# Two attention passes: the steps of TensorE, VectorE and ACT issued in another order

## The chip, the cores and the metric

The kernel runs on one core of a Trainium2 chip. The metric is the device time of one execution in microseconds (us). The engines are TensorE (PE in the rows), VectorE (DVE), ACT (ScalarE), GpSimd (POOL) and SyncE (SP), which issues most of the transfers. Each engine takes its own instructions in the order in which they are written; between engines only semaphores keep order.

## What is computed

Two layers run over 2048 tokens (2 sequences of 1024) of width 256: cross attention to 77 context rows, then a feed-forward part, each on the layer norm of the residual stream and added back with a gate. Cut to the attention, which is what matters here:

```python
q = (x @ Wq + bq).reshape(B, N, 16, 16)
scores = jnp.einsum('bnhd,bmhd->bhnm', q, k) * scale
attn = jax.nn.softmax(scores, axis=-1)
out = jnp.einsum('bhnm,bmhd->bnhd', attn, v).reshape(B, N, 256)
return jax.nn.relu(out @ W1 + b1) @ W2 + b2      # layer 0
return out @ Wo                                  # layer 1
...
x = x + jnp.tanh(g_xattn[0]) * xattn0(layernorm(x))
x = x + jnp.tanh(g_ffn[0]) * fp4_ffn(layernorm(x))
x = x + jnp.tanh(g_xattn[1]) * xattn1(layernorm(x))
x = x + jnp.tanh(g_ffn[1]) * top2_of_8_experts(layernorm(x))
```

## The kernel before, in words

The tokens are 16 tiles (TILES) of 128 rows. The stages follow each other with a barrier of all engines in between: preparation of keys and values, attention pass 0 (`attention(0)`, 46 to 180 us), the MLP of layer 0, the fp4 feed-forward part, attention pass 1 (`attention(1)`, 442 to 582 us), routing and experts. float32 products are made of high and low parts, three matmuls each (`three`, L1358 to L1360).

In an attention pass, x is normalised, transposed and multiplied by Wq in pairs of tiles; the rest is done tile by tile. The operations of a tile, each a small function in the part of its engine:

- VectorE: `normalise(p)` writes xn of a pair (L552); `x_low`, `q_low` take the low parts of the transposed x and of the query (L559, L566 or L569); `softmax_shift(t, h)` reduces the maxima of half h of the 16 heads and subtracts them into prob (L577, L582); `norm(t)` divides the values' sum (L591, L592); `o_low(t)` (L602); in pass 1 also `residual(t)` (L606) and `moments(t)` (L465), the statistics for the next layer norm.
- ACT: `x_high`, `q_high` (L1079, L1087), `exp(t, h)` writes exp(prob) once as float16 p_hi and once as float32 into prob (L1099, L1100), `p_out(t, g)` empties the transposed probabilities into pT (L1108), `o_high(t)` (L1118).
- GpSimd: `low_parts` writes p_lo = exp - p_hi, in two halves a tile (L989).
- TensorE: `x_transpose(p)` (L1406), `query(p)`, `scores(t, h)`, `p_transpose(t, g)` for p_hi, p_lo and the rest (L1444), `values(t)` (L1459), `o_transpose(t)` (L1466) and in pass 1 `project(t)`, the product with Wo.

prob, p_hi, p_lo, pT, attn and the parts of q exist once. PSUM banks 0 to 3 hold the scores, 4 and 5 the transposed probabilities, 6 in turn the values, the transposed output and the projection, 7 in turn x and the query. Every operation waits for the semaphore counts that its inputs and its buffer need (`att_wait`), so the order of the operations is free as long as it doesn't deadlock.

That order is written by hand in a function `step` of each engine. Step t of TensorE, for example, transposes the probabilities of tile t-1, then the output of t-2, makes the scores of t+1 and the values of t-1, and the query of the next pair last. VectorE and ACT run twelve of their steps in a loop on the engine (`Fori(0, 6)`, two steps each turn); TensorE's are written out. `aggregate(3, last=EARLY)` turns the statistics of the first 14 tiles of pass 1 into mean and variance, GpSimd makes rstd from them (`inverse_deviation`, an add and a power), and after the pass the same is done for the last two tiles; then rn, the normalised x for the routing, is made (L811).

## Time and profile before

| | |
|---|---|
| median of 3 runs | 799.55 us (798.21 to 802.42) |
| the profiled execution | 796.8 us |
| its span, first to last instruction | 795.0 us |
| PE busy | 606.7 us (76%) |
| DVE busy | 565.0 us (71%) |
| ACT busy | 368.3 us (46%) |
| POOL busy | 205.8 us (26%) |
| mean granted TensorE clock | 0.906 |

The span lies within the profiled execution's time; the rest is start and end outside the first and last instruction. Busy time counts the instructions' own time; matmuls overlap one another, so a busy PE is not PE at its peak. A row of a timeline gives the start and the length of an instruction or of a run of equal ones (x2 and so on), and in brackets how long the engine stood idle before it and whose work ended that.

### The profile page before, as it was taken

The numbers are of one execution on the slowest core, as the hardware profiler recorded it, in microseconds if no ns is written. First come the engines' busy times: TensorE is split into PE (matmuls) and PEld (weight loads), VectorE is DVE, ScalarE is ACT, GpSimd is POOL, SyncE is SP. The second block draws the span as 40 slices with busy tenths as digits, with TensorE's granted clock in tenths as the row PEclk, the third lists the DMA queues.
The fourth block names the chain that finished last, engine by engine and source line by source line (L and its number), as shares of the span: only waits on it lengthen the run. The fifth ranks groups of instructions, "written<-read, shape, count | busy, mean of one in ns | idle before, by whom it ended". The sixth has DMA issues, their size and how long they took to land.

```text
span 795.0 us, 16679 instructions
## 1 busy us (share of the span) xinstructions
PE 606.7 (76%) x5555; PEld 534.3 (67%) x5555; DVE 565.0 (71%) x1205; ACT 368.3 (46%) x905; POOL 205.8 (26%) x185
## 2 busy tenths in 40 slices
PE   4547787879934588888896599999874599999960
PEld 3237677769933377777785488888764389999950
DVE  5956766757898689999985367878747695455437
ACT  2335656563214444444443246565635355555530
POOL 3434243350020000000001133342500366555530
PEclk9999999999975599999998799999965599999995
DMA  7010000003000000000000000000059212222219
GB/s 219 1 60 1 2 2 2 2 2 110 0 1 0 0 1 0 0 0 0 0 1 1 0 2 2 2 2 2 2 177 381 73 48 80 75 81 78 77 50 307
DMA packets 27626, 36.62 MB, mean 46 GB/s; under 512 B 4024, under 2 KB 22265, under 8 KB 27438
## 3 DMA queue, kind: packets, MB, share of 16 engines
q1 hardware_dynamic: 23822, 25.56, 9.9%
q0 software_dynamic: 3744, 10.23, 4.2%
q8 instruction: 41, 0.67, 0.4%
q14 instruction: 19, 0.16, 0.1%
HBM read 26.47 MB, written 9.31 MB: 45 GB/s over the span
## 4 chain that ended last, share of the span: by engine, by line
PE 33%; DVE 22%; issue 6%; ACT 2%; DMA 1%; DVEq 1%; POOL 0%; SPq 0%; ACTq 0%; POOLq 0%
PE ps L1358 8%; PE ps L1359 7%; PE ps L1360 7%; PE ps L1459 3%; PE ps L1742 2%; DVE fhs L696 2%; DVE fh L754 2%; DVE x_sb L940 2%; DVE fha L705 1%; DVE fha L704 1%; PE ps L1684 1%; PE ps L1428 1%; DVE el_w L817 1%; PE ps L1678 1%; PE ps L1719 1%
## 5 line engine op out<-in xcount | busy, mean ns | idle before, releaser
L989 POOL TENSOR_TENSOR p_lo<-prob,p_hi 128x616 f16<-128x616 f32 x64 | 87.4, 1365 | 165.9 <-ACT prob L1100 162.4
L970 POOL TENSOR_TENSOR rstd<-mv,eps_col 128x16 f32<-128x16 f32 (+2 forms) x6 | 1.3, 209 | 272.7 <-DVE mv L471 272.7
L1108 ACT ACTIVATE pT<-ps 128x512 f32<-128x512 f32 (+1 forms) x96 | 50.7, 533 | 40.8 <-PE ps L1444 40.7
L577 DVE TENSOR_REDUCE smax<-ps 128x8 f32<-128x616 f32 x64 | 50.8, 794 | 19.0 <-PE ps L1360 12.8
L582 DVE TENSOR_TENSOR prob<-ps,smax 128x308 f32<-128x308 f32 x128 | 55.3, 474 | 7.3 <-POOL p_lo L989 3.0
L1358 PE MATMUL ps<-kbd_hi,q_hi 128*128 128x308 f32 x128 | 50.7, 396 | 10.7 <-DVE q_lo L566 9.3
L1032 POOL DMA_INDIRECT y_rows<-rn,dst_row x39 | 43.1, 1106 | 54.6 <-DVE rn L919 53.4
L460 DVE CAST ehT_hi<-ehid 128x512 fp32r<-128x512 f32 x39 | 16.7, 428 | 52.9 <-ACT ehid L1335 52.9
L1459 PE MATMUL ps<-vbd_flat,pT 128*128 128x34 bf16 (+1 forms) x1600 | 47.2, 183 | 6.0 <-ACT pT L1108 4.7
L1028 POOL DMA_INDIRECT xin<-x_rows,src_row x39 | 38.2, 979 | 52.5 <-DVE dst_row L886 40.9
L1099 ACT ACTIVATE p_hi<-prob 128x616 f16<-128x616 f32 x64 | 46.9, 733 | 9.6 <-DVE prob L582 9.4
L1459 PEld LDWEIGHTS ps<-vbd_flat,pT 128*128 128x128 f16 x1600 | 45.2, 97 | 8.9 <-ACT pT L1108 6.5
L1358 PE MATMUL ps<-wgu_hi,fxT_hi 128*128 128x352 f32 x128 | 45.0, 352 | 7.1 <-ACT fxT_lo L1219 7.1
L1321 ACT ACTIVATE eh<-ps 128x512 f32<-128x512 f32 x39 | 23.3, 597 | 57.4 <-PE ps L1360 57.3
L1358 PE MATMUL ps<-eh_w,ehT_hi 128*128 x156 | 47.1, 302 | 1.8 <-DVE ehT_lo L461 1.7
L1100 ACT ACTIVATE prob<-prob 128x616 f32<-128x616 f32 x64 | 46.8, 731 | 0.0
L1335 ACT ACTIVATE ehid<-ps,eb_now 128x128 f32<-128x128 f32 x156 | 44.4, 367 | 0.7 <-issue 0.7
L1360 PE MATMUL ps<-eh_w,ehT_lo 128*128 x156 | 43.8, 281 | 0.0
L1359 PE MATMUL ps<-el_w,ehT_hi 128*128 x156 | 43.7, 280 | 0.0
L1359 PE MATMUL ps<-wgu_lo,fxT_hi 128*128 128x352 f32 x128 | 42.3, 330 | 0.0
L1360 PE MATMUL ps<-wgu_hi,fxT_lo 128*128 128x352 f32 x128 | 42.2, 330 | 0.0
L1358 PE MATMUL ps<-wd_hi,fhT_hi 128*128 128x256 f32 x96 | 31.1, 324 | 14.4 <-ACT fhT_lo L1235 14.4
(280 smaller groups left out, 2034.1 us busy)
## 6 DMA issues: line engine op xcount, KB each, us to landing
el_w<-in_L_ffn_W_dram SPq DMA_DIRECT2D x16, 512.0 KB, 9.8
eh_w<-y_rows SPq DMA_DIRECT2D x16, 256.0 KB, 6.2
x_sb<-in_x_dram SPq DMA_DIRECT2D x4, 512.0 KB, 8.6
x_rows<-rn SPq DMA_DIRECT2D x4, 512.0 KB, 10.0
out_dram<-x_sb SPq DMA_DIRECT2D x16, 128.0 KB, 4.5
stage<-in_L_xattn_W_dram SPq DMA_DIRECT2D x2, 512.0 KB, 3.7
eb<-in_L_ffn_b_dram SPq DMA_DIRECT2D x1, 1024.0 KB, 9.4
w<-in_L_ffn_w_down_dram SPq DMA_DIRECT2D x1, 704.0 KB, 7.6
```

Source lines behind the costliest of these rows:

```text
L577: ch.link(dve.tensor_reduce(top.rearrange("p (b h) -> p b h", h=HPB), sc, AX.X, ALU.max))
L582: ins = dve.tensor_tensor(dst[:, one].rearrange("p (h m) -> p h m", m=M), sc[:, k], bcast(top[:, k * HPB:(k + 1) * HPB], 2, M), ALU.subtract)
L989: pool.tensor_tensor(p_lo[:, c], prob[:, c], p_hi[:, c], ALU.subtract).then_inc(s["lo"], 1)
L1032: pool.indirect_dma_start(y_rows, bass.IndirectOffsetOnAxis(ap=dst_row[:, j:j + 1], axis=0), ey[:, j % YRING], None) .then_inc(y_out[j % Y ...
L1099: act.activation(p_hi[:, c], prob[:, c], ACT.Exp).then_inc(s["hi"], 1)
L1100: act.activation(prob[:, c], prob[:, c], ACT.Exp).then_inc(s["exp"], 1)
L1108: act.activation(dst, ps[:, 4 + g % 2, 0:(c[g + 1] - c[g]) * P // 2], ACT.Copy).then_inc(s["pev"], 1)
L1335: ins = act.activation(ehid[:, j % 2, f], ps[:, 2 + j % 2, f * P:(f + 1) * P], ACT.Relu, bias=eb1_now[:, j % 2, f:f + 1])
L1358: pe.matmul(out, l_hi, r_hi, start=start, stop=False)
L1359: pe.matmul(out, l_hi, r_lo, start=False, stop=False)
L1360: return pe.matmul(out, l_lo, r_hi, start=False, stop=stop)
L1459: ins = pe.matmul(o, pT[:, at], vbd[:, n, b, j, part, 0:w], start=(j == 0 and i == 0), stop=(j == PT - 1 and i == 4), skip_group_check=True)
```

## The change

All three `step` functions are rewritten in one form: step k issues each operation for the tile k + d, with a distance d of its own, if that tile exists. The loops of VectorE and ACT and the hand-written first and last steps are gone, and every step is written out. The functions of the operations, their waits and the buffers are as they were. GpSimd's program is as it was too. The names and distances can be read in the new text:

```diff
@@ VectorE
-                def step(t, pair=None, query=None, back=True, front=True):
-                    if front:
+                def step(k):
+                    t = k
+                    if 0 <= t - 2 < TILES:
+                        norm(t - 2)
+                    if 0 <= t < TILES:
                         softmax_shift(t, 0)
...
+                    if 0 <= t - 2 < TILES:
+                        o_low(t - 2)
+                    if 0 <= t + 1 < TILES and t % 2:
+                        q_low((t + 1) // 2)
+                    if 0 <= t + 2 < TILES and t % 2 == 0:
+                        x_low((t + 2) // 2)
+                    if 0 <= t - 4 < TILES and n:
+                        att_wait(dve, n, "res", t - 3)
+                        moments(t - 4)
+                    if 0 <= t - 2 < TILES and n:
+                        residual(t - 2)
+                    if 0 <= t < TILES:
                         softmax_shift(t, 1)
...
+                    if 0 <= t + 4 < TILES and t % 2 == 0:
+                        normalise((t + 4) // 2)
...
-                with dve.Fori(0, 6) as i:
-                    ch.loop(i, per)
-                    step(2 * i + 2, pair=i + 2)
-                    step(2 * i + 3, query=i + 2)
...
-                if n:
-                    aggregate(3, last=EARLY)
-                step(16, front=False)
-                step(17, front=False)
+                for k in range(-4, TILES + 4):
+                    step(k)
+                    if n and k == EARLY + 3:
+                        aggregate(3, last=EARLY)
@@ ACT
+                def step(k):
+                    t = k
+                    if 0 <= t + 2 < TILES and t % 2 == 0:
+                        x_high((t + 2) // 2)
+                    if 0 <= t - 2 < TILES:
+                        o_high(t - 2)
+                    if 0 <= t - 1 < TILES:
                         p_out(t - 1, 0)
...
                         p_out(t - 1, 1)
+                        p_out(t - 1, 2)
+                    if 0 <= t < TILES:
                         exp(t, 0)
...
                         exp(t, 1)
...
+                    if 0 <= t + 2 < TILES and t % 2 == 0:
+                        q_high((t + 2) // 2)
@@ TensorE
+                def step(k):
+                    t = k
+                    if 0 <= t - 1 < TILES:
                         p_transpose(t - 1, 0)
...
                         p_transpose(t - 1, 1)
+                    if 0 <= t - 2 < TILES and n:
+                        project(t - 2)
+                    if 0 <= t - 1 < TILES:
                         p_transpose(t - 1, 2)
...
+                    if 0 <= t + 1 < TILES:
+                        scores(t + 1, 0)
+                    if 0 <= t - 1 < TILES:
                         values(t - 1)
...
+                    if 0 <= t + 2 < TILES and t % 2 == 0:
+                        query((t + 2) // 2)
+                    if 0 <= t + 3 < TILES and t % 2:
+                        x_transpose((t + 3) // 2)
+                    if 0 <= t + 1 < TILES:
+                        scores(t + 1, 1)
+                    if 0 <= t - 1 < TILES:
+                        o_transpose(t - 1)
```

How this moves the instructions, at three places. A line number of the changed kernel is smaller than that of the kernel before (L1106 is o_high's L1118, L1067 x_high's L1079, L1096 p_out's L1108, L1087 and L1088 the exponentials' L1099 and L1100, L1075 q_high's L1087).

ACT, pass 0, one step of the kernel before (the written-out step behind the loop):

```order
L1108 ACTIVATE pT<-ps 128x512
L1118 ACTIVATE aT_hi<-ps 128x2x128
L1108 ACTIVATE pT<-ps 128x512
L1099 ACTIVATE p_hi<-prob 128x616
L1100 ACTIVATE prob<-prob 128x616
L1108 ACTIVATE pT<-ps 128x256
L1099 ACTIVATE p_hi<-prob 128x616
L1100 ACTIVATE prob<-prob 128x616
```

ACT, pass 0, an even step of the changed kernel, with the q_high behind it:

```order
L1067 ACTIVATE xT_hi<-ps 128x512
L1106 ACTIVATE aT_hi<-ps 128x2x128
L1096 ACTIVATE pT<-ps 128x512 x2
L1096 ACTIVATE pT<-ps 128x256
L1087 ACTIVATE p_hi<-prob 128x616
L1088 ACTIVATE prob<-prob 128x616
L1087 ACTIVATE p_hi<-prob 128x616
L1088 ACTIVATE prob<-prob 128x616
L1075 ACTIVATE q_hi<-ps,bq_col 128x256 x2
```

o_high has moved ahead of all of p_out, the third p_out ahead of the first exponential, and x_high to the head of the step; q_high stays at its end.

TensorE, pass 0, between one step and the next, before; attn is the output that o_transpose takes:

```order
L1360 MATMUL ps<-xT_hi,wq_lo 128x256
L1444 MATMUL ps<-ident_h,p_hi 128x128 x8
L1466 MATMUL ps<-ident,attn 128x128 x2
L1444 MATMUL ps<-ident_h,p_lo 128x128 x8
L1444 MATMUL ps<-ident_h,p_hi 128x128 x2
L1444 MATMUL ps<-ident_h,p_lo 128x128 x2
L1358 MATMUL ps<-kbd_hi,q_hi 128x308
```

The same place of the changed kernel:

```order
L1338 MATMUL ps<-kbd_hi,q_lo 128x308
L1444 MATMUL ps<-ident,attn 128x128 x2
L1422 MATMUL ps<-ident_h,p_hi 128x128 x8
L1422 MATMUL ps<-ident_h,p_lo 128x128 x8
L1422 MATMUL ps<-ident_h,p_hi 128x128 x2
L1422 MATMUL ps<-ident_h,p_lo 128x128 x2
L1336 MATMUL ps<-kbd_hi,q_hi 128x308
```

o_transpose has moved ahead of all the transposes of the probabilities, and the query, which closed the step (wq in its last row), now stands in front of the second half of the scores, whose last row is seen here.

VectorE, end of pass 1, before: `aggregate` (BN_AGGR) of 14 tiles, and the last two tiles behind it.

```order
L606 SCALAR_TENSOR_TENSOR x_sb<-ps,tanh_g,x_sb 128x256
L465 BN_STATS bn<-x_sb 128x6
L471 BN_AGGR mv<-bn 128x2 x14
L591 RECIPROCAL rsum<-ps 128x16
L592 TENSOR_TENSOR attn<-ps,rsum 128x256
L602 TENSOR_TENSOR oT_lo<-ps,oT_hi 128x256
L606 SCALAR_TENSOR_TENSOR x_sb<-ps,tanh_g,x_sb 128x256
L465 BN_STATS bn<-x_sb 128x6
L591 RECIPROCAL rsum<-ps 128x16
L592 TENSOR_TENSOR attn<-ps,rsum 128x256
L602 TENSOR_TENSOR oT_lo<-ps,oT_hi 128x256
L606 SCALAR_TENSOR_TENSOR x_sb<-ps,tanh_g,x_sb 128x256
```

The same end in the changed kernel:

```order
L591 RECIPROCAL rsum<-ps 128x16
L592 TENSOR_TENSOR attn<-ps,rsum 128x256
L602 TENSOR_TENSOR oT_lo<-ps,oT_hi 128x256
L465 BN_STATS bn<-x_sb 128x6
L606 SCALAR_TENSOR_TENSOR x_sb<-ps,tanh_g,x_sb 128x256
L471 BN_AGGR mv<-bn 128x2 x14
L465 BN_STATS bn<-x_sb 128x6 x2
L471 BN_AGGR mv<-bn 128x2 x2
L799 TENSOR_SCALAR rn<-x_sb,mv,rstd 128x256 x16
```

The aggregate of 14 tiles has moved behind the last residual (L606), and the statistics of the last two tiles behind it.

## Rows read from the trace of the kernel before

**Rows 1.** Windows: us; busy PE, PEld, DVE, ACT, POOL; PEclk, DMA, GB/s

```profile
75.20:90.40 15.20, 11.61 (x184) 10.59 (x184) 11.01 (x26) 9.91 (x21) 5.47 (x4) 1.00 0.01 2
90.40:105.40 15.00, 12.84 (x184) 11.75 (x184) 9.84 (x22) 8.43 (x19) 5.46 (x4) 0.89 0.01 2
...
501.00:516.00 15.00, 13.89 (x204) 12.32 (x201) 11.76 (x27) 8.82 (x19) 5.47 (x4) 1.00 0.00 1
```

**Rows 2.** Timeline of GpSimd, attention pass 0; start us, us, row, [idle before]

```profile
70.43 2.84 POOL L989 TENSOR_TENSOR p_lo<-prob,p_hi 128x616 f16<-128x616 f32 x2 [7.84 <-ACT prob L1100]
76.30 2.85 POOL L989 TENSOR_TENSOR p_lo<-prob,p_hi 128x616 f16<-128x616 f32 x2 [3.03 <-ACT prob L1100]
...
90.91 2.85 POOL L989 TENSOR_TENSOR p_lo<-prob,p_hi 128x616 f16<-128x616 f32 x2 [3.36 <-ACT prob L1100]
...
106.79 2.86 POOL L989 TENSOR_TENSOR p_lo<-prob,p_hi 128x616 f16<-128x616 f32 x2 [4.63 <-ACT prob L1100]
...
171.97 2.84 POOL L989 TENSOR_TENSOR p_lo<-prob,p_hi 128x616 f16<-128x616 f32 x2 [2.97 <-ACT prob L1100]
```

**Rows 3.** Timeline of GpSimd, attention pass 1

```profile
466.10 2.85 POOL L989 TENSOR_TENSOR p_lo<-prob,p_hi 128x616 f16<-128x616 f32 x2 [7.38 <-ACT prob L1100]
...
570.75 2.83 POOL L989 TENSOR_TENSOR p_lo<-prob,p_hi 128x616 f16<-128x616 f32 x2 [4.07 <-ACT prob L1100]
...
573.84 2.58 POOL L971 TENSOR_TENSOR rstd<-rstd,eps_col 128x14 f32<-128x14 f32 x1
```

**Rows 4.** Waits of pass 0: us in total, times, longest us

```profile
DVE xT_lo L559 <- ACT xT_hi L1079: 17.6, 8, 2.4
```

**Rows 5.** Timeline of all engines, pass 0, two tiles from 120 us

```profile
120.25 0.73 DVE L552 TENSOR_SCALAR xn<-x_sb,mv,rstd 128x256 f32 x2
...
122.38 1.45 PE L1459 MATMUL ps<-vbd_flat,pT 128*128 128x34 bf16 x50
...
126.02 0.62 PE L1444 MATMUL ps<-ident_h,p_hi 128*128 128x128 f16 x8
...
126.31 0.84 ACT L1087 ACTIVATE q_hi<-ps,bq_col 128x256 fp32r<-128x256 f32 x2 [3.11 <-PE ps L1360]
...
127.51 0.39 ACT L1118 ACTIVATE aT_hi<-ps 128x256 f32 x1
...
128.06 0.43 DVE L602 TENSOR_TENSOR aT_lo<-ps,aT_hi 128x256 f32 x1 [0.31 <-ACT aT_hi L1118]
128.25 0.74 ACT L1099 ACTIVATE p_hi<-prob 128x616 f16<-128x616 f32 x1
128.41 0.87 DVE L566 SCALAR_TENSOR_TENSOR q_lo<-ps,bq_col,q_hi 128x256 fp32r<-128x256 f32 x2
...
129.68 2.84 POOL L989 TENSOR_TENSOR p_lo<-prob,p_hi 128x616 f16<-128x616 f32 x2 [5.53 <-ACT prob L1100]
...
130.48 0.80 DVE L577 TENSOR_REDUCE smax<-ps 128x8 f32<-128x616 f32 x1 [1.21 <-PE ps L1360]
131.42 0.86 DVE L582 TENSOR_TENSOR prob<-ps,smax 128x308 f32<-128x308 f32 x2
```

**Rows 6.** Timeline of TensorE, end of pass 0, the last tile's values

```profile
176.45 1.44 PE L1459 MATMUL ps<-vbd_flat,pT 128*128 128x34 bf16 x50 [0.74 <-ACT pT L1108]
```

**Rows 7.** Timeline, start of pass 0: normalise of the second pair beside p_lo

```profile
59.55 1.35 POOL L989 TENSOR_TENSOR p_lo<-prob,p_hi 128x616 f16<-128x616 f32 x1 [6.45 <-ACT prob L1100]
59.64 1.74 DVE L552 TENSOR_SCALAR xn<-x_sb,mv,rstd 128x256 f32<-128x256 f32 x2
...
61.43 1.12 PE L1406 MATMUL ps<-ident,xn 128*128 128x128 f32 x4 [3.51 <-DVE xn L552]
```

**Rows 8.** Timeline, end of pass 1: aggregate, last residual, rn

```profile
571.56 1.04 DVE L471 BATCH_NORM_AGGREGATE mv<-bn 128x2 f32<-128x6 f32 x14
...
581.10 0.48 DVE L606 SCALAR_TENSOR_TENSOR x_sb<-ps,tanh_g,x_sb 128x256 f32<-128x256 f32 x1 [1.07 <-PE ps L1360]
...
583.50 5.25 DVE L811 TENSOR_SCALAR rn<-x_sb,mv,rstd 128x256 f32<-128x256 f32 x16 [1.18 <-POOLq L334]
```

85 lines of the change are left out of this document (6 added, 79 removed).

## The prediction

> **What bounds the kernel now.** I read the busy time by stretch first, then GpSimd's own timeline as a clock of the loop, then the waits, and last one tile in order of time.
>
> Neither attention pass is bound by one engine throughout. In the first pass TensorE is busy 11.61 of 15.20 us at full clock and VectorE 11.01; in the second, TensorE 13.89 of 15.00 and VectorE 11.76 [rows 1]. GpSimd's p_lo comes once a tile and lasts 2.84 us, so its starts show the pace: in pass 0 from tile 1 (70.43) to tile 15 (171.97) 101.54 us, that is 14 tiles at 7.25 us; a pair of tiles takes 14.61 us (76.30 to 90.91) where the clock is 1.00, and 15.88 us (90.91 to 106.79) where it is 0.89 [rows 1, 2]. In pass 1 it is 104.65 us for the same 14 tiles [rows 3]. In front of each p_lo in the loop GpSimd waits 3.0 to 4.6 us for ACT's exponentials [rows 2]. The rest is latency: VectorE stands 17.6 us in pass 0 just in front of x_low, once a pair for some 2.2 us, for x_high, which ACT does after both exponentials of its step [rows 4]. So the time is the length of a chain through five in-order queues, and order is what sets it.
>
> **The change part by part.** No operation of the tiles is added or dropped; the buffers stay, with their waits. Both programs that were loops (VectorE, ACT) are written out; I cost that at nothing, since the steps in front of and behind the loops are written out already and GpSimd's pace shows no gap there [rows 2]. If fetching code did cost, VectorE's chain below would carry it.
>
> *The pair of tiles in pass 0.* Four moves matter: x_high comes first in ACT's step and x_low in front of the second half of the softmax shift, so that the query's operand is there when TensorE wants it; the x transposes move one step earlier; p_out(2) goes ahead of the exponentials; o_transpose goes to the end of TensorE's step. I walked the new queues by the old durations. In a step, p_lo of the last tile lands, then TensorE transposes it, ACT empties the banks, values start: 1.64 us (174.81 to 176.45, a place where nothing else is in the way) [rows 2, 6]. From there the longest path over two tiles is: values, query and a half of the scores, 3.64 us (122.38 to 126.02); 0.29 until ACT takes q_high, 0.84 for it; then o_high, 0.39, which now stands behind it; 0.16 to VectorE; o_low 0.35 (128.06 to 128.41), q_low 0.87, the second half of the shift 1.80 (130.48 to 131.42, and 0.86); 0.07 to ACT; the exponentials until GpSimd starts, 1.43 (128.25 to 129.68); GpSimd's last half 1.42 [rows 5]. The sum with the first 1.64 is 12.9 us a pair. The other loop, p_lo to p_lo within each tile, is shorter: 1.5 us to the exponentials, 1.43, and 2.84 for the two halves, 5.8 a tile or 11.6 a pair. TensorE's own work is 11.6 us in 15.2, below both. So 12 tiles at 6.45 and the last two, which have no query, at 5.8: 77.4 + 11.6 = 89.0 us instead of 101.54, **12.5 us less**.
>
> *The start of pass 0.* TensorE waits 3.51 us for the normalised second pair [rows 7]. It is now made while the first query is on its way. Of the 3.51 I take 2.9, because the x transposes then stand in front of the second half of tile 0's scores. Between 0 and 3.5: **2.9 us less**.
>
> *Pass 1.* Here TensorE is the near limit: it idles 1.11 of 15.00 us [rows 1], so the present pair (15.28 us) cannot fall below some 14.15. Two small stalls stay in my walk: project waits for o_low every second tile, because o_high stands behind q_high, 0.45 us; and 0.15 for p_lo. That makes 14.75 us a pair for 12 tiles and, for the last two, 13.2: 101.7 instead of 104.65, **3.0 us less**. Its start: the same wait for the second normalised pair goes, but the masks add TensorE work to this stretch. The nearest row is pass 0's 3.51 us [rows 7]; between 0 and that I take **2.0 us less**. The last tile's project no longer stands between two waits: **0.5 us less**.
>
> *The end of pass 1 gets longer.* The aggregate of 14 tiles (1.04 us) ran while TensorE worked; GpSimd's power on it, 2.58 us, also [rows 3, 8]. In the new order it is issued behind the last residual, and GpSimd's second, short power stands behind the long one. From the last residual's end (581.58) to rn it is 1.92 us now (583.50) [rows 8]. New: aggregate 1.04, hand-over and add 0.4, power 2.58, then the second add, the short power and the hand-over, of which I know only that they fit into today's 1.92 us beside the moments and the short aggregate: 1.1. That makes 5.1 us. **3.2 us more**; its cover is gone and nothing else covers it, since the routing needs rn.
>
> *A price that the walk holds only in part.* normalise is the one SBUF to SBUF operation with a scalar among VectorE's steps. In the old loop it never met GpSimd. Where it did, at 59.64, with p_lo started at 59.55, its two instructions took 1.74 us instead of 0.73 [rows 5, 7], 1.0 us more, and p_lo's half had 1.26 us to run. In the new order normalise is the last operation of VectorE's even step, issued in the walk at 2.7 us after the last p_lo, while the next p_lo starts at 2.9. It will be held to the end of the first half, about 1.4 us. I charge nothing: VectorE then starts norm at 4.45 us, and TensorE wants its result at 5.3. [...]
>
> **The sum.** 12.5 + 2.9 + 3.0 + 2.0 + 0.5 − 3.2 = 17.7 us. Against the profiled execution, whose time is 796.8 us (span 795.0), that is 779.1. The median of the three runs is 799.55, 2.75 above that execution; on its level the forecast is **782 us**.
>
> **The rivals.**
>
> [...] Chance 0.10.
>
> *The order does not matter*, since a chain through prob, p_lo and PSUM bank 6 bounds both orders. Then the pair stays at 14.6 us, and the time at 799.5. Against it: GpSimd waits 3 us and more for ACT at every tile [rows 2], and each buffer's own loop comes to at most 11.6 us a pair. Chance 0.04.
>
> *Slower: TensorE's clock.* Everything above takes the clock as full. [...] For it: the new order puts transposes and waits in other places. Against it: the stretches of pass 1, where TensorE is busiest, stand at 1.00, and the new order makes pass 0 more like them. Chance 0.04.
>
> **How the numbers follow.** The forecast case has 0.82. Its bounds: at best both passes reach their floors, 11.6 and 14.15 us a pair, 6 × 1.3 + 6 × 0.6 = 11.4 us below 782, at 770.6; at worst it goes towards the first rival. The range 770 to 794 leaves out most of the three rivals. A measurement of this kernel can tell about 0.5%, 4 us, from no change, so faster is below 795.5: the forecast case and 0.06 of the held rival, 0.88. Within 0.5%: 0.04 of the held rival and 0.04 for no effect, 0.08. Slower: 0.04.
>
> **What would show it.** Starts of p_lo in pass 0 some 12.9 us apart per pair, in pass 1 some 14.75, alternating between a longer and a shorter tile. The wait of VectorE for x_high gone from the waits. In pass 1 TensorE nearly always busy, with waits for o_low left. normalise at 1.7 us or more per two instructions instead of 0.73. At the end of pass 1, aggregate behind the last residual and 5.1 us from there to rn. The forecast is wrong if pass 0's pair is above 14 us, if TensorE waits in front of o_transpose for norm by more than some tenths, or if the granted clock in the passes is below 0.95.

## The result, and the profile after

The changed kernel takes 777.60 us (median of 4 runs, 776.17 to 779.04) beside 798.88 us (4 runs, 798.06 to 802.42) for the kernel before on the same chip: ratio 0.9725, 95% interval 0.969 to 0.976, 21.3 us less. The forecast was 782 us, with 770 to 794 as its range. The profiled execution took 777.71 us, its span is 776.0 us, 19.0 less than the 795.0 of before, whose profiled execution (796.8 us) was 2.1 us below that kernel's median.

First GpSimd's timeline of the changed kernel: p_lo as the clock of the two passes, with the memset behind pass 0. Columns are start us, us, row, and in brackets the idle time before it.

```profile
65.93 2.68 POOL L977 TENSOR_TENSOR p_lo<-prob,p_hi 128x616 f16<-128x616 f32 x2 [2.87 <-ACT prob L1088]
...
97.43 2.88 POOL L977 TENSOR_TENSOR p_lo<-prob,p_hi 128x616 f16<-128x616 f32 x2 [2.87 <-ACT prob L1088]
104.81 1.36 POOL L977 TENSOR_TENSOR p_lo<-prob,p_hi 128x616 f16<-128x616 f32 x1 [4.51 <-ACT prob L1088]
106.83 1.37 POOL L977 TENSOR_TENSOR p_lo<-prob,p_hi 128x616 f16<-128x616 f32 x1 [0.66 <-ACT prob L1088]
111.08 2.87 POOL L977 TENSOR_TENSOR p_lo<-prob,p_hi 128x616 f16<-128x616 f32 x2 [2.87 <-ACT prob L1088]
...
156.47 2.67 POOL L977 TENSOR_TENSOR p_lo<-prob,p_hi 128x616 f16<-128x616 f32 x2 [2.87 <-ACT prob L1088]
...
164.46 0.56 POOL L995 MEMSET w<- 64x256 f32 x2 [1.91 <-DVEq L334]
...
448.24 2.69 POOL L977 TENSOR_TENSOR p_lo<-prob,p_hi 128x616 f16<-128x616 f32 x2 [2.87 <-ACT prob L1088]
...
546.52 1.36 POOL L977 TENSOR_TENSOR p_lo<-prob,p_hi 128x616 f16<-128x616 f32 x1 [3.45 <-ACT prob L1088]
```

They answer to [rows 2, 3]. Cut at these marks, with the first xn of pass 0 (46.26 us before, 46.05 after) and of pass 1 (442.28 and 427.66), the memset behind pass 0 (180.12 and 164.46) and rn (583.50 and 563.30), the span falls into these pieces:

| piece | before | after | difference | forecast |
|---|---|---|---|---|
| up to the first xn | 46.26 | 46.05 | −0.2 | 0 |
| pass 0, first xn to p_lo of tile 1 | 24.17 | 19.88 | −4.3 | −2.9 |
| pass 0, p_lo of tile 1 to tile 15 | 101.54 | 90.54 | −11.0 | −12.5 |
| pass 0, to the memset | 8.15 | 7.99 | −0.2 | 0 |
| MLP and fp4 part, to the next xn | 262.16 | 263.20 | +1.0 | 0 |
| pass 1, first xn to p_lo of tile 1 | 23.82 | 20.58 | −3.2 | −2.0 |
| pass 1, p_lo of tile 1 to tile 15 | 104.65 | 98.28 | −6.4 | −3.0 |
| pass 1, p_lo of tile 15 to rn | 12.75 | 16.78 | +4.0 | +2.7 |
| from rn on | 211.5 | 212.7 | +1.2 | 0 |

The last row and the one of the stages between the passes hold the same instructions in both kernels. Over the profiles of all fourteen kernels of this document, one execution each, the one takes 211.4 to 213.2 us and the other 262.2 to 266.7 us. So +1.2 and +1.0 lie within what one profile differs from another.

Next the windows of the changed kernel, a pair of tiles in each pass (us; busy PE, PEld, DVE, ACT, POOL; PEclk, DMA, GB/s); they answer to [rows 1].

```profile
97.43:111.08 13.65, 11.70 (x192) 10.56 (x187) 12.55 (x25) 10.23 (x19) 5.47 (x4) 1.00 0.01 2
470.50:484.75 14.25, 13.88 (x206) 12.60 (x205) 12.82 (x27) 9.77 (x18) 5.55 (x5) 1.00 0.01 3
```

In pass 1 TensorE is busy 13.88 of 14.25 us: it is the bound there now. In pass 0 it is busy 11.70 of 13.65, and VectorE 12.55. What fills VectorE in pass 0 stands in its timeline:

```profile
97.41 3.04 DVE L552 TENSOR_SCALAR xn<-x_sb,mv,rstd 128x256 f32<-128x256 f32 x2
100.37 0.24 DVE L591 RECIPROCAL rsum<-ps 128x16 f32<-128x16 f32 x1
100.65 0.42 DVE L592 TENSOR_TENSOR attn<-ps,rsum 128x256 f32<-128x256 f32 x1
```

And what TensorE does about it, in its own:

```profile
101.13 0.44 PE L1444 MATMUL ps<-ident,attn 128*128 128x128 f32 x2 [0.90 <-DVE attn L592]
```

normalise takes 3.04 us for two instructions instead of 0.73 [rows 5], norm is late behind it, and o_transpose (L1444 of this kernel) and everything behind it on TensorE waits 0.90 us. The pairs of pass 0 come 11.99, 13.25, 13.64, 13.65, 13.65, 12.95 and 11.41 us apart. Those of pass 1 are 14.2 to 14.3, and the last, which has no query, 12.85.

Of the single instructions, the view of the tile xn (count, then duration in ns min/median/max, first and last start), once for the two of 97.4 us and once for two of pass 1:

```profile
L552 DVE TENSOR_SCALAR xn<-x_sb,mv,rstd x2: 1535/1558/1582, 97.4 to 98.9; 128x256 f32<-128x256 f32 x2
...
L552 DVE TENSOR_SCALAR xn<-x_sb,mv,rstd x2: 402/914/1427, 469.0 to 470.3; 128x256 f32<-128x256 f32 x2
```

In pass 0 **each** of the two instructions is as long as one half of p_lo (1.36 us) and some 0.2 more. In pass 1 only the first is (p_lo from 468.86 to 470.24), and the second, started at 470.3 in the gap of 0.24 us before the next half, takes 0.40. That next half is then the longer one, 1.46 us where the half at the same place of the next tile, with no normalise beside it, takes 1.36:

```profile
470.48 1.46 POOL L977 TENSOR_TENSOR p_lo<-prob,p_hi 128x616 f16<-128x616 f32 x1 [0.24 <-ACT prob L1088]
...
478.29 1.36 POOL L977 TENSOR_TENSOR p_lo<-prob,p_hi 128x616 f16<-128x616 f32 x1 [0.24 <-ACT prob L1088]
```

The end of pass 1, VectorE's and GpSimd's timeline together; it answers to [rows 8]:

```profile
551.71 0.48 DVE L606 SCALAR_TENSOR_TENSOR x_sb<-ps,tanh_g,x_sb 128x256 f32<-128x256 f32 x1 [2.51 <-PE ps L1338]
...
557.87 0.48 DVE L606 SCALAR_TENSOR_TENSOR x_sb<-ps,tanh_g,x_sb 128x256 f32<-128x256 f32 x1 [1.17 <-PE ps L1338]
558.27 1.02 DVE L471 BATCH_NORM_AGGREGATE mv<-bn 128x2 f32<-128x6 f32 x14
...
559.67 2.59 POOL L959 TENSOR_TENSOR rstd<-rstd,eps_col 128x14 f32<-128x14 f32 x1
562.22 0.20 POOL L958 TENSOR_TENSOR rstd<-mv,eps_col 128x2 f32<-128x2 f32 x1
562.50 0.70 POOL L959 TENSOR_TENSOR rstd<-rstd,eps_col 128x2 f32<-128x2 f32 x1
563.30 3.00 DVE L799 TENSOR_SCALAR rn<-x_sb,mv,rstd 128x256 f32<-128x256 f32 x9 [3.08 <-POOLq L334]
```

From the end of the last residual (558.35) to rn it is 4.95 us, against 1.92 before [rows 8]. The chain aggregate, power, second add, short power stands there as forecast. Ahead of it the residual of tile 14 waits 2.51 us for TensorE's projection, which runs at the lower clock; a window of the stretch:

```profile
550.00:552.00 2.00, 2.00 (x13) 1.77 (x11) 0.29 (x1) 0.60 (x1) 0.00 (x0) 0.50 0.00 0
```

### The profile page after: what moved, and what is told of

The parts are those of the page before. It is cut to its first block, busy times and chain, and to the rows that moved or that the text cites. A ratio compares the mean times of both kernels' runs of the same rounds, so it can differ in the third digit from the quotient of the medians.

```text
span 776.0 us, 16192 instructions
## 1 busy us (share of the span) xinstructions
PE 604.4 (78%) x5555; PEld 534.9 (69%) x5555; DVE 576.0 (74%) x1205; ACT 379.0 (49%) x905; POOL 206.5 (27%) x185
## 4 chain that ended last, share of the span: by engine, by line
PE 34%; DVE 19%; issue 7%; ACT 2%; DMA 2%; POOL 2%; DVEq 1%; POOLq 0%; SPq 0%; ACTq 0%
PE ps L1336 8%; PE ps L1337 7%; PE ps L1338 7%; PE ps L1437 2%; PE ps L1709 2%; DVE fhs L684 2%; DVE fh L742 2%; PE ps L1422 2%; DVE x_sb L928 2%; DVE fha L693 2%; DVE fha L692 1%; PE ps L1651 1%; POOL p_lo L977 1%; PE ps L1686 1%; PE ps L1645 1%
## 5 line engine op out<-in xcount | busy, mean ns | idle before, releaser
L1096 ACT ACTIVATE pT<-ps 128x512 f32<-128x512 f32 (+1 forms) x96 | 48.0, 528 | 17.2 <-PE ps L1422 15.6
L1336 PE MATMUL ps<-kbd_hi,q_hi 128*128 128x308 f32 x128 | 48.3, 377 | 7.0 <-DVE q_lo L566 5.5
L1087 ACT ACTIVATE p_hi<-prob 128x616 f16<-128x616 f32 x64 | 45.7, 715 | 10.3 <-DVE prob L582 10.2
L1088 ACT ACTIVATE prob<-prob 128x616 f32<-128x616 f32 x64 | 45.3, 708 | 0.0
```

Of the source, the lines that this page charges most:

```text
L1087: act.activation(p_hi[:, c], prob[:, c], ACT.Exp).then_inc(s["hi"], 1)
L1088: act.activation(prob[:, c], prob[:, c], ACT.Exp).then_inc(s["exp"], 1)
L1096: act.activation(dst, ps[:, 4 + g % 2, 0:(c[g + 1] - c[g]) * P // 2], ACT.Copy).then_inc(s["pev"], 1)
L1336: pe.matmul(out, l_hi, r_hi, start=start, stop=False)
```

## The experiments

Twelve kernels were run, each against the kernel before on the same chip. Where two of them are compared with each other, it is through their ratios and their profiles. In the profiles of all of them p_lo from tile 1 to tile 15 is called the loop of a pass, and two tiles of it a pair.

### Does writing out the loops do nothing?

`loops_out`: the kernel before, its order kept.

```diff
-                with dve.Fori(0, 6) as i:
-                    ch.loop(i, per)
+                for i in range(6):
                     step(2 * i + 2, pair=i + 2)
                     step(2 * i + 3, query=i + 2)
...
-                with act.Fori(0, 6) as i:
+                for i in range(6):
```

> The kernel before with its order kept, and the loops of VectorE and ACT written out as the changed kernel has them. Theory (the order gives the gain, the loops cost nothing): p_lo stays at 14.6 us a pair in pass 0 at full clock, the exponentials stay at 733 and 731 ns mean, and the time is within 0.5% of the kernel before (795 to 803 us). Rival (part of the gain comes from the loops being gone, for which speaks that the exponentials of the changed kernel are at 715 and 708 ns): the pair falls to 14.2 us or less, and the time by 4 us or more.

Measured: 794.04 us (median of 12 runs) against 798.42, ratio 0.9927 (0.9902 to 0.9952): 4.4 us less, as the rival had it. GpSimd's timeline of this kernel, pass 0:

```profile
83.54 2.85 POOL L986 TENSOR_TENSOR p_lo<-prob,p_hi 128x616 f16<-128x616 f32 x2 [5.49 <-ACT prob L1097]
89.55 2.86 POOL L986 TENSOR_TENSOR p_lo<-prob,p_hi 128x616 f16<-128x616 f32 x2 [3.16 <-ACT prob L1097]
97.76 2.84 POOL L986 TENSOR_TENSOR p_lo<-prob,p_hi 128x616 f16<-128x616 f32 x2 [5.35 <-ACT prob L1097]
```

The pair is 14.22 us (83.54 to 97.76) where it was 14.61. Over the six pairs that is 2.3 us. The two pairs of 15.75 us, where the clock fell to 0.89 on the mean in the kernel before [rows 1, 2], are gone too, another 2.3 us; the loop of pass 0 takes 97.09 us instead of 101.54, that of pass 1 103.43 instead of 104.65. The theory falls: writing the loops out is worth about 4 us in the old order. The changed order with the loops kept was not run, so that the same 4 us are part of the 21 is likely and not shown. The 0.4 us a pair don't seem to sit in one place; one step of about 0.1 us is that from the start of the maxima to the start of the subtraction, 0.94 us before (130.48 to 131.42, [rows 5]) and 0.84 now (126.92 to 127.76). Why the clock stays up is not shown. The profiled execution (795.15 us, one of the slower of its twelve), with a span of 793.4 us, is only 1.6 us shorter than that of before: it took 4.6 us more between the passes (174.87 to 441.60, 266.73 us instead of 262.16); that is taken up again under `both_repairs`. Of the rival's reason nothing is left: the exponentials stay at 733 and 731 ns, so their 715 and 708 ns in the changed kernel come from the order; why, stays open.

### What does the held normalise cost?

`norm_left_out`: it leaves out the normalise of the pairs from 2 on, so its output is not the reference's.

```diff
                     if 0 <= t + 4 < TILES and t % 2 == 0:
-                        normalise((t + 4) // 2)
+                        if t < 0:
+                            normalise((t + 4) // 2)
+                        else:
+                            att_wait(dve, n, "xt", (t + 4) // 2)
+                            dve.memset(scratch[:, :], 0.0).then_inc(s["xn"], 1)
```

> The changed kernel with the normalise of the pairs from 2 on left out in both passes: its two instructions are replaced by one memset of a single column that raises the semaphore, so the queries of those pairs are made from stale xn and the output is not the reference's. Nothing else differs. Theory (in pass 0 normalise is held through both halves of p_lo, 3.03 us for two instructions instead of 0.73, and norm, o_transpose and all of TensorE behind them are late by it): p_lo of a pair of tiles in pass 0 comes every 11.6 to 12.2 us instead of 13.65, TensorE's waits of 0.90 us for attn go, pass 1's pair stays at 14.0 to 14.3, and the time falls by 6 x 1.5 = 9 us, to 767 to 770 us. Rival (normalise is only beside the path, the pair of 13.65 us is bound by values, q_high and the exponentials): the pair stays above 13.2 us and the time above 774 us.

Measured: 772.03 us, ratio 0.9670 (0.9623 to 0.9716). Every full pair of pass 0 is now 12.53 to 12.55 us, and the loop 86.12 instead of 90.54; that of pass 1 is unchanged, 98.10. So where normalise met p_lo in pass 0, it cost 1.1 us a pair, 4.4 us in all, and nothing in pass 1. The theory stands on the cause; its 1.5 us a pair and its floor of 11.6 to 12.2 were too hopeful, and the time is above its 767 to 770. The 12.54 us that are left are the path that the prediction walked; a period of it in this kernel's timeline, from values to the values of two tiles later:

```profile
95.18 1.45 PE L1441 MATMUL ps<-vbd_flat,pT 128*128 128x34 bf16 x50
99.08 0.84 ACT L1079 ACTIVATE q_hi<-ps,bq_col 128x256 fp32r<-128x256 f32 x2 [1.47 <-PE ps L1342]
...
101.35 0.79 DVE L577 TENSOR_REDUCE smax<-ps 128x8 f32<-128x616 f32 x1
...
104.47 1.36 POOL L981 TENSOR_TENSOR p_lo<-prob,p_hi 128x616 f16<-128x616 f32 x1 [0.26 <-ACT prob L1092]
...
107.73 1.45 PE L1441 MATMUL ps<-vbd_flat,pT 128*128 128x34 bf16 x50
```

Values, the query and half of the scores are 3.90 us to q_high; from there q_high, o_high, o_low and q_low are 2.27 to the maxima; maxima, subtractions and exponentials 3.12 to p_lo's last half; that half, its transposes and the third p_out 3.26 to the next values. The sum is 12.55 us.

`norm_before_o_low`: the same operation, only moved to where GpSimd is idle.

```diff
                     if 0 <= t < TILES:
                         softmax_shift(t, 0)
+                    if 0 <= t + 4 < TILES and t % 2 == 0:
+                        normalise((t + 4) // 2)
                     if 0 <= t - 2 < TILES:
                         o_low(t - 2)
...
-                    if 0 <= t + 4 < TILES and t % 2 == 0:
-                        normalise((t + 4) // 2)
```

> The changed kernel with normalise moved within the same VectorE step, from its end to just behind the first half of the softmax shift and ahead of o_low, where GpSimd is idle in pass 0 (it waits for the exponentials there). Theory (the hold by p_lo costs the time, not normalise as such): normalise takes 0.7 to 0.8 us for its two instructions in pass 0 instead of 3.03; its 0.73 us now stands ahead of o_low, q_low and the second half of the shift, so the pair in pass 0 comes to 12.4 to 12.9 us instead of 13.65, pass 1 stays within 0.3 us a pair, and the time falls by 5 to 7 us, to 771 to 773 us. Rival (the hold costs nothing on the path): the pair gets longer by the 0.7 us that now stands on the path, and the time is 778 to 782 us.

Measured: 776.44 us, ratio 0.9721 (0.9682 to 0.9760). The view of the tile xn in this kernel, all 32 instructions:

```profile
L552 DVE TENSOR_SCALAR xn<-x_sb,mv,rstd x32: 402/406/414, 46.2 to 507.8; 128x256 f32<-128x256 f32 x32
```

None is held any more. In pass 0 the middle of that path can be read off this kernel too: o_low stands behind o_high, and that behind q_high, which ended at 100.74:

```profile
101.04 0.42 DVE L602 TENSOR_TENSOR aT_lo<-ps,aT_hi 128x256 fp32r<-128x256 f32 x1 [1.11 <-ACT aT_hi L1106]
101.38 0.86 DVE L566 SCALAR_TENSOR_TENSOR q_lo<-ps,bq_col,q_hi 128x256 fp32r<-128x256 f32 x2
```

Pass 0 has the same pairs as without normalise, 12.53 to 12.55 us, and a loop of 86.10. But pass 1 lost 2.8 us, its pair went from 14.27 to 14.86: there normalise's 0.73 us now stands ahead of o_low, and project waits for o_low. In the waits of pass 1 (455 to 541 us; us in total, times, longest) that is, of this kernel,

```profile
PE ps L1336 <- DVE oT_lo L602: 4.2, 10, 0.5
```

where the changed kernel has

```profile
PE ps L1336 <- DVE oT_lo L602: 2.2, 6, 0.4
```

That is 2.0 us of the 2.8. The theory was right on the hold and wrong on pass 1, and the time lies between its 771 to 773 and the rival's 778 to 782 us.

`norm_end_of_odd`: at the end of VectorE's odd steps, one step earlier.

```diff
-                    if 0 <= t + 4 < TILES and t % 2 == 0:
-                        normalise((t + 4) // 2)
+                    if 0 <= t + 5 < TILES and t % 2:
+                        normalise((t + 5) // 2)
```

> The changed kernel with normalise one step earlier, at the end of VectorE's odd steps. There VectorE waits 0.90 us for the values anyway, and the two halves of p_lo have a gap of 0.3 to 0.7 us between them in that tile (83.79 to 93.19 us of the changed kernel). Theory (normalise is held to the end of the half of p_lo in flight, and goes ahead in a gap between the halves; only back-to-back halves hold it through both): the two instructions take 1.2 to 2.0 us instead of 3.03, and 0.9 us of that lies in VectorE's wait, so the pair in pass 0 falls from 13.65 to 12.5 to 13.0 us, pass 1 stays within 0.6 us a pair, and the time is 771 to 776 us. Rival (normalise is held through all of p_lo wherever they meet): it takes 2.8 us or more, and the pair stays above 13.4 us.

Measured: 799.47 us, ratio 1.0012, pairs of 14.5 us and more in both passes while normalise is issued: a miss by some 25 us. The hold was as the theory said, 1.89 us for two. What it had left out is that xn exists once: normalise may only write it when TensorE has transposed the pair before, and x_transpose stands late in the same odd step. Its timeline:

```profile
98.48 1.89 DVE L552 TENSOR_SCALAR xn<-x_sb,mv,rstd 128x256 f32<-128x256 f32 x2 [1.38 <-PE ps L1384]
```

VectorE stands 1.38 us in front of it, norm is late by that and the hold, and TensorE waits up to 1.8 us for attn. This run thus says nothing on what bounds the pair without the hold.

`norm_two_inputs`: another form at the old place.

```diff
-                        ins = dve.tensor_scalar(xn[:, k], x_sb[:, t], mv[:, 2 * n, t, 0:1], rstd[:, 2 * n, bass.ds(t, 1)],
-                                                ALU.subtract, ALU.mult)
+                        ins = dve.scalar_tensor_tensor(out=xn[:, k], in0=x_sb[:, t], scalar=mv[:, 2 * n, t, 0:1],
+                                                       in1=bcast(rstd[:, 2 * n, t:t + 1], 2, D), op0=ALU.subtract, op1=ALU.mult)
```

> The changed kernel with normalise in another form at the same place: (x - mean) x rstd as one scalar_tensor_tensor whose second input is rstd, broadcast along the row, in the place of the per-row scalar. The result is the same. Theory (any VectorE instruction that reads and writes SBUF alone waits for GpSimd's p_lo): it is held as before, 2.9 us or more for two instructions in pass 0, pair 13.65 us, time within 3 us of the changed kernel's 777.6. Rival (only the one-tensor form with per-row scalars is held): 0.7 to 1.0 us for two, pair 12.54 us in pass 0, and about 4 us less.

Measured: 778.13 us (2 runs), ratio 0.9724. In pass 0 the two take 3.17 us, 1590 and 1657 ns, where two that meet no p_lo take 0.88 us, and the pair is 13.79 us. This form is held as well. The rival falls; that every operation from SBUF to SBUF is held is not shown by two forms.

### Which moves give the gain?

Each of these undoes one move in the changed kernel.

`x_parts_back`:

```diff
@@ VectorE
-                    if 0 <= t + 2 < TILES and t % 2 == 0:
-                        x_low((t + 2) // 2)
...
                         softmax_shift(t, 1)
+                    if 0 <= t + 2 < TILES and t % 2 == 0:
+                        x_low((t + 2) // 2)
@@ ACT
-                    if 0 <= t + 2 < TILES and t % 2 == 0:
-                        x_high((t + 2) // 2)
...
                         exp(t, 1)
+                    if 0 <= t + 2 < TILES and t % 2 == 0:
+                        x_high((t + 2) // 2)
```

> The changed kernel with x_high put back to the end of ACT's even step, ahead of q_high, and x_low behind the second half of the softmax shift; the x transposes and the query stay where the change has them. Theory (the early x_high and x_low are what takes VectorE's wait of 2.2 us a pair away): TensorE waits at the query for x_low, about 2 to 3 us once a pair, since the half of the scores stands behind the query; the pair grows by 1.5 to 3 us in both passes and the time by 18 to 36 us, to 796 to 814 us. Rival (the wait was only the place where another loop showed): the time stays below 785 us.

Measured: 815.93 us, ratio 1.0214 (1.0180 to 1.0248), slower than the kernel before. The pair in pass 0 is 14.64 us, and 15.8 where the clock falls again; in pass 1 16.4 to 18.0. Its waits in pass 0, 76 to 150 us:

```profile
DVE xT_lo L559 <- ACT xT_hi L1067: 11.0, 5, 2.3
PEld ps L1336 <- DVE xT_lo L559: 10.3, 5, 2.1
PE ps L1336 <- DVE xT_lo L559: 9.8, 5, 2.0
```

The wait of 2.2 us a pair [rows 4] is back, and TensorE stands in front of the query for it. The theory holds in kind; the pair of pass 0 grew by 1.0 us only and that of pass 1 by 2.2 and more, and the time is just above its 796 to 814. Without this move the others together are slower than the old order; they stand on the operand being early, since the query is now in front of half of the scores.

`p_out_2_back` (ACT: exp(t, 0) goes ahead of p_out(t − 1, 2) again):

```diff
                         p_out(t - 1, 1)
-                        p_out(t - 1, 2)
                     if 0 <= t < TILES:
                         exp(t, 0)
+                    if 0 <= t - 1 < TILES:
+                        p_out(t - 1, 2)
+                    if 0 <= t < TILES:
                         exp(t, 1)
```

> The changed kernel with one move undone: ACT's third p_out stands again between the first and the second half of the exponentials. Theory (values is on the loop of the pair, and waits for the third p_out): values start later by the first half's exponentials, 1.2 us a tile, of which 0.3 us come back since the exponentials start earlier; the pair grows by 1 to 1.8 us in pass 0 and by 0.5 to 1.5 us in pass 1, and the time by 9 to 18 us, to 787 to 796 us. Rival (the exponentials are the path and values have room): no change within 2 us, or 1 to 3 us less.

Measured: 793.80 us, ratio 0.9936 (0.9911 to 0.9960), 16 us above the changed kernel. Pairs 13.96 and 15.69 us, 0.3 and 1.4 more. As the theory had it, values waits for the third p_out: in 76 to 150 us

```profile
PE ps L1439 <- ACT pT L1096: 5.8, 11, 0.8
```

a wait that the changed kernel does not have from 79 to 151 us. The 0.3 us of pass 0 are a net figure: in this order the two instructions of normalise take 1.60 us, not 3.04, so only one of them is held. Against the 12.54 us of a pair without the hold it is 1.4 us, as in pass 1.

`norm_behind_shift`:

```diff
-                    if 0 <= t - 2 < TILES:
-                        norm(t - 2)
                     if 0 <= t < TILES:
                         softmax_shift(t, 0)
+                    if 0 <= t - 2 < TILES:
+                        norm(t - 2)
```

> The changed kernel with one move undone: norm stands again behind the first half of the softmax shift in VectorE's step. Theory (o_transpose at the end of TensorE's step only pays since norm is the first thing VectorE does in the next step): norm comes 1.65 us later in every tile, TensorE waits for it ahead of its whole next step, and the pair grows by 1.5 to 3.3 us in both passes, the time by 20 to 40 us, to 798 to 817 us. Rival (the first half of the shift is worth as much as norm, since the exponentials wait for it): within 5 us of the changed kernel.

Measured: 794.67 us, ratio 0.9925 (0.9896 to 0.9954), 17 us above the changed kernel. Pairs 14.18 and 15.7 us, TensorE waits for attn in every tile (9.1 us in 11 waits, 76 to 150 us). The mechanism is the theory's, its 20 us were too much. Here too normalise takes 1.78 us for two in pass 0: against 12.54 us the pair is 1.6 us longer, what the theory gave norm's delay, and against the changed kernel, which pays for the hold, 0.5.

`o_transpose_back`:

```diff
                         p_transpose(t - 1, 0)
+                    if 0 <= t - 2 < TILES:
+                        o_transpose(t - 2)
+                    if 0 <= t - 1 < TILES:
                         p_transpose(t - 1, 1)
...
-                    if 0 <= t - 1 < TILES:
-                        o_transpose(t - 1)
```

> The changed kernel with one move undone: o_transpose stands again in the next step of TensorE, between the two first groups of p_transpose, instead of at the end of its step. Theory (the held normalise hurts because norm is behind it and o_transpose stands last in TensorE's step with no work behind which its wait could hide): TensorE's wait of 0.90 us for attn goes, the pair in pass 0 falls from 13.65 to 12.5 to 13.1 us, pass 1 stays within 0.2 us a pair, and the time falls by 3 to 6 us to 772 to 775 us. Rival (the early o_transpose is what gives the gain, since o_high and o_low then come sooner): the pair in pass 0 rises above 14 us, and the time to 781 us or more.

Measured: 782.32 us, ratio 0.9784 (0.9752 to 0.9817), 4.7 us above the changed kernel. TensorE's wait for attn falls from 0.90 to 0.36 us, as the theory said, and yet the pair grows to 13.86 us in pass 0 and to 14.84 in pass 1. The rival was right on the time; its pair above 14 us did not come, but for one at the lower clock. The early o_transpose is worth more than the wait it takes on. That o_high and o_low then come sooner, its reason, was not measured.

`query_last`:

```diff
-                    if 0 <= t + 2 < TILES and t % 2 == 0:
-                        query((t + 2) // 2)
...
                     if 0 <= t + 1 < TILES:
                         scores(t + 1, 1)
+                    if 0 <= t + 2 < TILES and t % 2 == 0:
+                        query((t + 2) // 2)
```

> The changed kernel with one move undone: the query stands again behind the second half of the scores in TensorE's even step. Theory (the chain values, query, half of the scores, q_high, o_high, o_low, q_low, shift sets the pair, in every order of its TensorE part): q_high comes 0.9 us later but the half of the scores 1.4 us earlier; as q_high's o_high is next on ACT, o_low and q_low are late by 0.9 us, so the pair in pass 0 grows by 0.5 to 1.0 us and in pass 1 by 0 to 0.6, and the time by 3 to 9 us to 781 to 787 us. Rival (the second half of the shift is what is late, so scores earlier are a gain): 1 to 6 us less.

Measured: 778.44 us, ratio 0.9731 (0.9682 to 0.9780), the time of the changed kernel. The loops take 89.51 and 98.05 us, 1.0 and 0.2 less than there. In time both expectations miss; in the loops the rival's sign comes out. In this order the pairs of pass 0 lie between 12.51 and 13.65 us, and they go with the hold: in this kernel's timeline normalise takes 1.83 us for two at 86.17 and 98.67, and the pairs from there are 12.5 us; it takes 3.04 at 111.17 and 124.82, and the pairs are 13.65. So one held instruction is free and two cost 1.1 us a pair. What the theory had wrong is q_high: it took it to come later by the query. q_high waits for the query and, as q exists once, for the scores of the pair before (L1070, L1071). Both lie between values and q_high in either order: 3.84 us here (97.70 to 101.54), 3.90 in `norm_left_out`. That is why the query's place makes no difference, and it fits the path.

### The end of pass 1, and the two repairs together

`aggregate_early`:

```diff
                         moments(t - 4)
+                    if n and k == EARLY + 3:
+                        aggregate(3, last=EARLY)
                     if 0 <= t - 2 < TILES and n:
                         residual(t - 2)
...
                 for k in range(-4, TILES + 4):
                     step(k)
-                    if n and k == EARLY + 3:
-                        aggregate(3, last=EARLY)
```

> The changed kernel with the aggregate of the first 14 tiles of pass 1 issued one place earlier, right behind the moments of tile 13 and ahead of the residual of tile 15. Theory (the order of VectorE's queue alone puts the aggregate, 1.02 us, and GpSimd's power on it, 2.59 us, behind the last residual): from the last residual's end to rn falls from 4.95 us to about 2.0 us, and the time falls by 2.5 to 3.0 us, to about 775 us. Rival (the waits of VectorE in the last steps leave the aggregate late in any case, or the routing waits for something else): less than 1 us.

Measured: 774.38 us, ratio 0.9684 (0.9648 to 0.9720), 3.2 us below the changed kernel. Its timeline at the end of pass 1:

```profile
556.54 1.04 DVE L471 BATCH_NORM_AGGREGATE mv<-bn 128x2 f32<-128x6 f32 x14
557.50 0.45 DVE L606 SCALAR_TENSOR_TENSOR x_sb<-ps,tanh_g,x_sb 128x256 f32<-128x256 f32 x1
...
557.95 2.59 POOL L959 TENSOR_TENSOR rstd<-rstd,eps_col 128x14 f32<-128x14 f32 x1
...
561.57 1.71 DVE L799 TENSOR_SCALAR rn<-x_sb,mv,rstd 128x256 f32<-128x256 f32 x5 [2.69 <-POOLq L334]
```

From the end of the last residual (557.95) to rn it is 3.62 us, not the 2.0 expected: the power still ends last. From the start of the aggregate to rn it is 5.03 us in both kernels (558.27 to 563.30, 556.54 to 561.57); the move only starts that chain sooner. From p_lo of tile 15 (547.51) to rn it is 14.06 us instead of 16.78, 2.7 less, and not all of that is the move's. A window of this kernel at the place of the one at 550 us above:

```profile
551.00:553.00 2.00, 1.52 (x28) 1.32 (x26) 0.48 (x1) 0.98 (x2) 0.00 (x0) 1.00 0.00 0
```

TensorE's clock is at full there, and the statistics of tile 13, up to which the orders are the same, start 8.58 us behind p_lo of tile 15 instead of 9.76. So 1.2 us of the 2.7 are the clock and 1.5 the move. The seven other profiles with the changed kernel's late aggregate and this clock at 1.00 take 15.3 to 15.9 us, which says the same. The direction is the theory's, the size in the profile is half of it; that the medians lie 3.2 us apart is more than the move explains.

`both_repairs`: that, and normalise in two places, by pass.

```diff
                         softmax_shift(t, 0)
+                    if 0 <= t + 4 < TILES and t % 2 == 0 and n == 0:
+                        normalise((t + 4) // 2)
...
-                    if 0 <= t + 4 < TILES and t % 2 == 0:
+                    if 0 <= t + 4 < TILES and t % 2 == 0 and n:
                         normalise((t + 4) // 2)
```

> The changed kernel with two repairs together: normalise ahead of o_low in pass 0 alone (in pass 1 it stays at the end of the step), and the early aggregate one place earlier. Theory (the two losses are separate, and normalise ahead of o_low hurts in pass 1 only, where it lengthened the pair from 14.27 to 14.86 us): pass 0 from p_lo of tile 1 to 15 in 86.1 us, pass 1 in 98.3 us, last residual to rn about 2 us, and 7.4 us less in all than the changed kernel: 769 to 772 us. Rival (what the passes gain is partly given back in the stages behind them, as norm_before_o_low's median, only 1.2 us below the changed kernel's, may say): 773 to 776 us.

Measured: 771.99 us, ratio 0.9655 (0.9626 to 0.9684), 0.7% below the changed kernel and the fastest of all, so it beats both kernels; it is at the upper end of the theory's 769 to 772. The loops take 86.11 and 98.48 us, p_lo of tile 15 to rn 14.09, all as in the single runs. Of the 6.9 us that these three make, the profile shows 3.3 in the span (772.7). Nearly all of the rest went in the stages between the passes, as the rival had it, though the median lies below its 773 to 776: from the memset behind pass 0 (160.76) to the xn of pass 1 (427.25) 266.49 us instead of 263.20. Two places hold it. Windows of the first 3 us of the MLP, of the kernel before, the changed one and this:

```profile
180.12:183.12 3.00, 3.00 (x25) 3.00 (x26) 0.80 (x2) 0.84 (x2) 0.56 (x2) 1.00 0.48 154
```

```profile
164.46:167.46 3.00, 3.00 (x14) 3.00 (x15) 0.58 (x1) 0.00 (x0) 0.56 (x2) 0.50 0.52 152
```

```profile
160.76:163.76 3.00, 3.00 (x14) 3.00 (x15) 0.57 (x1) 0.00 (x0) 0.55 (x2) 0.50 0.50 155
```

The MLP begins at the lower clock in both new kernels, with 14 matmuls in 3 us where there were 25. They part in the 7 us behind that, the changed kernel first:

```profile
167.46:174.46 7.00, 7.00 (x61) 7.00 (x61) 4.97 (x10) 3.36 (x8) 0.00 (x0) 0.99 0.79 248
```

```profile
163.76:170.76 7.00, 7.00 (x55) 7.00 (x55) 4.39 (x8) 3.35 (x8) 0.00 (x0) 0.87 0.75 246
```

Up to GpSimd's add for 14 tiles it makes 1.1 us (245.39 and 246.46 us from the memset). And the last stretch of the fp4 part, windows of the changed kernel, then of this one:

```profile
419.85:421.85 2.00, 1.48 (x7) 0.84 (x5) 0.31 (x1) 1.26 (x4) 0.00 (x0) 0.91 0.00 0
```

```profile
417.22:419.22 2.00, 1.68 (x7) 0.97 (x5) 0.32 (x1) 0.96 (x4) 0.00 (x0) 0.50 0.00 0
```

There the clock came back to full in the one (1.00 from 420.30 to 421.85 us) and not in the other; the stretch between GpSimd's add for 14 tiles and its add for the last two takes 16.55 us (409.85 to 426.40) in the one and 18.78 (407.22 to 426.00) in the other, for the same instructions. That is the other 2.2 us. It is no steady cost of the repair, nor of a faster pass: `x_parts_back`, slower than the kernel before, has 0.63 over the MLP's first 3 us and 18.77 us in that last stretch, `loops_out` 0.50 and 18.77, `norm_behind_shift` 0.69 and 15.44. Executions of one kernel differ likewise: of its six runs the three with a granted clock of 0.89 on the mean took 772.7 to 774.5 us, the three with 0.90 or 0.91 769.6 to 771.3, and the profiled one is of the first kind.

## Why the prediction was right, and where its steps were off

The direction and the time (777.6 against 782) are right, and so is the mechanism in the main: the time is that of waits between queues, and the order sets them. That the sum came out so near is in part luck: in the profile its pieces are off by 0.2 to 3.4 us and about 11 in all, with both signs, and leave 1.3 us. Its steps one by one:

- **"Written out, I cost that at nothing."** This failed. `loops_out` measured 4.4 us: in its profile 4.45 us in the loop of pass 0, half of it from 0.4 us a pair and half from the pairs at the lower clock, and 1.2 us in pass 1. The forecast put all of its 17.7 us down to the order. The prediction looked at the written-out steps at the ends of the loop and saw no gap in GpSimd's pace; one pair at each end is no test for 0.4 us in 14.6.
- **The pair of pass 0 at 12.9 us.** Where nothing is held the pair is 12.54 us (`norm_left_out`, `norm_before_o_low`). The loop took 90.54 us instead of 89.0, since the charge below was missing: without it 86.1, better than the walk. The walk's durations were read in the kernel with loops, whose pair `loops_out` shortens by 0.4 us, which is the size of this difference; its path is the one found under `norm_left_out`. Its reading that GpSimd waits 3.0 to 4.6 us in front of each p_lo was too narrow, the waits go up to 5.6 us (5.53 in [rows 5]); nothing in the sum hangs on that.
- **"I charge nothing" for normalise.** This failed in pass 0. The walk let it wait for the first half of p_lo alone. It is two instructions, and there each was held by one half: 3.04 us. TensorE then stood 0.90 us for attn, and the pair paid 1.1 us. The held rival (normalise is held through both halves; chance 0.10, and the one towards which the bounds go at worst) came true in part: both halves had gone by (100.31 us) before norm started (100.37), and o_transpose waited. No run shows it in both passes: measured are 1.1 us a pair in pass 0, over about four of six pairs' worth, and none in pass 1. One of the signs given for a failed forecast, TensorE in front of o_transpose by more than some tenths, was there; the other two (pair above 14, clock below 0.95 in the passes) were not. The error of 4.4 us was offset by the loops and by pass 1; that is the luck.
- **How normalise was held.** Its two instructions took 1535 and 1582 ns beside halves of 1.36 us, where they take 0.40 to 0.41 us each in `norm_before_o_low`. The first had ended by 99.0 us, while p_lo's second half ran until 100.3: the one instruction was held by the one half, as the walk had it. What the walk forgot is the second instruction, which then met the second half. Which of the two engines comes first, at this distance, the rows don't tell: VectorE's row starts at 97.41, 0.02 us ahead of p_lo's, and is held all the same.
- **Pass 1 at 14.75 us a pair.** It is 14.27, and the loop gained 6.4 us instead of 3.0. The two small stalls of the walk, 0.45 us for o_low and 0.15 for p_lo, were too large: TensorE's wait for o_low comes to 2.2 us in six times. Of the 3.4 us missed, 1.2 are what `loops_out` gained there. The floor of 14.15 us from TensorE's busy time held.
- **The starts.** −4.3 and −3.2 us instead of −2.9 and −2.0. In pass 0 the wait of 3.51 us is gone as a whole. The rest is that the matmuls run faster sooner: the 12 of tile 1's scores that took 3.2 us before (62.20 to 65.42) start 0.26 us apart, later ones 0.14 apart, and the change from one to the other came at 65.5 us and comes at 58.4 now. By an estimate from these rows that is some 1.5 us. The windows give a granted clock of 1.00 for the whole stretch in both kernels, so they don't show it. In pass 1 the granted clock of this stretch is 0.71 before and 0.68 now, and the start varies: 20.58 us here, and 19.8 to 20.3, at 0.72 to 0.74, in three other kernels with the same order at this place.
- **The end of pass 1.** "5.1 us from residual to rn" measured 4.95; from p_lo of tile 15 it is 4.0 us more instead of 2.7. The remainder is TensorE at the lower clock there, 0.50 from 550 to 552 us: in the seven other profiles of this end at full clock it is 2.6 to 3.1 us more, so the forecast term holds. Why the clock fell is open; TensorE waits 1.11 us for p_lo of tile 15 in `aggregate_early` too, where it did not fall. The rest of my term, 0.5 us gained by the last tile, is not to be seen.
- **The clock.** The slower rival did not come. How much of a loop at the lower clock would use up the gain no run shows; a pair of before took 15.88 us at 0.89 on the mean and 14.61 at 1.00 [rows 1, 2]. The loops of both passes are at 1.00, where that of pass 0 had 0.97 before; `loops_out` has this too. Between the passes the changed kernel took 1.0 us more, 0.7 up to GpSimd's add for 14 tiles and 0.4 behind it, which is within the spread of the profiles.

Of the four moves that the prediction called the ones that matter, three were undone singly: x_high with x_low costs 38 us, the third p_out 16, o_transpose 5. The fourth, the x transposes in their new place, was not tried. Of two moves that it did not list, norm ahead of the shift costs 17 us and the query less than can be told. They don't add up to 21; each opens a wait (in front of the query, of values, of o_transpose) on which the others depend.

## What to carry to other kernels

Where several in-order queues pass a tile around, walk one period by measured durations, and count each queue's instructions singly: a price that holds for one instruction can be paid by each of two (here 1.54 and 1.58 us). Place an operation that another engine holds up in the trace where that engine is idle (0.40 to 0.41 us an instruction in `norm_before_o_low`), in each pass by itself, and check that its buffer is free that early. When an order is changed, follow what was deliberately early (here an aggregate in front of a power of 2.6 us), and time the loop form apart from the order (here 4.4 us).

## What the runs showed of the hardware that was not expected

- normalise, a VectorE operation from SBUF to SBUF, is held for one half of p_lo per instruction where it met p_lo on GpSimd in pass 0 of the changed kernel: 1.53 to 1.58 us instead of 0.40 in the form with two scalars (`tensor_scalar`), and, in `norm_two_inputs`, 1.58 to 1.68 instead of 0.48 in the form with a broadcast second input. GpSimd loses nothing by that: both halves take 2.88 us at 97.43, and 2.88 at 83.63 in `norm_left_out`, with no normalise. Where VectorE got in first, in the gaps of pass 1, it was p_lo's half that took 1.46 us instead of 1.36 (470.48 and 478.29).
- Loops on VectorE and ACT cost 0.4 us per turn of two tiles in pass 0 (14.61 against 14.22 us) and 0.2 in pass 1 (15.28 against 15.11).
- TensorE's granted clock differs over the same instructions in the fourteen profiles: 0.50 to 1.00 over the MLP's first 3 us, and one and the same stretch of the fp4 part takes 15.44 to 18.78 us. The six executions of `both_repairs` alone have means from 0.89 to 0.91 and times from 769.6 to 774.5 us. What decides it is not shown; the kernel before, the only one with loops, is also the only one at 1.00 there.
